# Rows of maxima and first inputs issued by ScalarE, packed constants, register loads moved, and a new order of the steps, in a decoder layer with two attentions and routed experts

## The chip, the cores and the metric

The kernel runs on one core of a Trainium2 chip. TensorE multiplies matrices into PSUM banks, VectorE (DVE), ScalarE (ACT) and GpSimd (POOL) work on tiles in SBUF and PSUM, and SyncE (SP) issues DMA transfers. POOL and ScalarE can issue transfers too. Each engine runs its own instructions in order, and semaphores tie them together. The metric is the time of one execution in microseconds, lower is better.

## The reference

A post-norm decoder layer on x of shape (8, 256, 256), float32, with a context of (8, 77, 192) and its mask. In short:

```
x = layernorm(x + self_attention(x))       # 16 query heads, 4 key/value heads of 64, rotary positions, softmax, Wo, bo
x = layernorm(x + cross_attention(ctx, x)) # 4 heads of 64; keys are 77 masked context rows and the 256 own rows;
                                           # layernorm of ctx and of x first, rms norm of queries and keys
logits = x @ gate_w.T                      # 8 experts
w, sel = top_k(logits, 2); w = softmax(w)
x = layernorm(x + sum_e w_full[:, e] * (x @ expert_w[e].T))
```

In the cross-attention x is normalized again, though it already comes from a layer norm: `ln = layernorm(latents, ln_l_g, ln_l_b)`.

## The kernel before

Batch by batch (8 batches of 256 rows, two tiles of 128) the work is cut into steps. A step's name begins with its stage: `a_` self-attention, `b_` cross-attention, `c_` gate and experts, `s_` the routed experts. For batches 0 to 5 the rows go to their two experts by routing: POOL scatters them to a region per expert in DRAM, and after the last batch's self-attention 32 tiles of 128 rows (16 steps of two) are fetched, multiplied by their expert's weights and put back; POOL gathers the results. Batches 6 and 7 are multiplied by all eight experts (`c_expert`, `c_acc`).

A float32 product is made of three matmuls on a high and a low part (lines 701 to 703, 802 to 804). The high part is copied by ScalarE, the low part made by VectorE or POOL.

The order of all steps on each engine is written by hand in the table `ORDER`, as words such as `7.a_mrow:3/A`: batch 7, step `a_mrow` of group 3, into PSUM bank A. Each engine executes its list; every step waits for the semaphores of what it needs, and a step that fills a bank waits for the one that emptied it.

The row of maxima: for a group of four heads, VectorE takes the maximum of the scores per query (`a_mx`, line 1396), TensorE transposes these (`a_mrow`, line 756), ScalarE copies them negated to `mrow` (`a_neg`, line 1057). SP sends them as one more row of the queries' tile `t`, in two transfers, one for each tile of 128 rows (`a_row`, line 659). The second matmul of each score (line 767) has that row among its 65, so that the maximum is subtracted by the product. `a_scores` waits for the row ahead of its first matmul (line 766). The cross-attention does the same once a batch (`b_neg`, `b_row` at line 674, `b_scores` at line 894). Group and batch together give 40 rows.

On SP's list: weights (`w_load`), inputs (`a_ldx`, `a_ldn`, `b_ldc`), three transfers of `consts` (identity, cosines, sines), 13 of `gains`, four of `s_consts`, then the rows, copies to DRAM, and in the routed stage `s_pad` (for each of eight experts a register is loaded from `pad_at`, and 128 rows of `bo` are written behind the expert's last row, lines 604 and 605), `s_get` (register from `row_of`, fetch of a tile, lines 618 and 619) and `s_put`.

The routed stage on TensorE: `s_turn` transposes the two tiles of a step (line 972), `s_mm` multiplies them; ahead of each tile's six matmuls it loads the column of the expert's weights into a register (line 979). Two lines of each:

```
col = nc.tensor.value_load(col_of[0:1, 2 * i + j:2 * i + j + 1], min_val=0, max_val=(E - 1) * D)
r_hi, r_lo = (w[:, bass.ds(col + at, D)] for w in (w_hi, w_lo))
```

Layer norms: VectorE takes the statistics (`stats`, line 1346 on), POOL the root (line 1248), VectorE applies both (line 1356). `b_ln` takes the statistics of the once normalized `x1` for the second normalization, `b_z` applies them. In the last batch `b_res` adds the residual (`xr`), `b_st` and `b_x2` normalize it to `x`, which TensorE turns (line 716) for the gate.

## Time and profile before

| | |
|---|---|
| runs, us | 649.93, 654.71, 648.71 (median 649.93) |
| profiled execution, us | 650.21, span 648.4 |
| TensorE's mean granted clock | 0.975 |
| busy us (share) | PE 596.8 (92%), DVE 517.0 (80%), ACT 361.2 (56%), POOL 232.9 (36%) |
| chain that ended last | PE 75%, DVE 12%, issue 5%, ACT 3% |
| transfers of `mrow` to `t` | 64, 2 KB each |

A row of a timeline gives the start of an instruction, its duration, and in brackets how long its engine stood idle before it and what ended that. "issue" stands for time that no recorded work explains. A queue such as SPq lists the instructions that issue transfers, not the transfers.

### The profile page before, as it was taken

The numbers are of one execution on the slowest core, as the hardware profiler recorded it, in microseconds if no ns is written. First come the engines' busy times: TensorE is split into PE (matmuls) and PEld (weight loads), VectorE is DVE, ScalarE is ACT, GpSimd is POOL, SyncE is SP. The second block draws the span as 40 slices with busy tenths as digits, with TensorE's granted clock in tenths as the row PEclk, the third lists the DMA queues.
The fourth block names the chain that finished last, engine by engine and source line by source line (L and its number), as shares of the span: only waits on it lengthen the run. The fifth ranks groups of instructions, "written<-read, shape, count | busy, mean of one in ns | idle before, by whom it ended". The sixth has DMA issues, their size and how long they took to land.

```text
span 648.4 us, 13392 instructions
## 1 busy us (share of the span) xinstructions
PE 596.8 (92%) x4688; PEld 565.5 (87%) x4688; DVE 517.0 (80%) x1278; ACT 361.2 (56%) x694; POOL 232.9 (36%) x225
## 2 busy tenths in 40 slices
PE   3799999999999999999999999999999799989673
PEld 3689899999999899999999999989998688888673
DVE  3875797789879898989898889788989673676787
ACT  3786467358745684577367646764568224662100
POOL 5773342224213354324332433240534101314661
PEclk9899999999999999999999999999999799999958
DMA  5640010001000010000010000000001334342442
GB/s 149 192 156 2 3 32 3 2 17 38 2 1 27 13 50 33 25 16 18 35 34 6 18 33 18 23 17 1 34 22 35 115 99 131 109 138 83 129 131 81
DMA packets 32769, 33.54 MB, mean 52 GB/s; under 512 B 7256, under 2 KB 29184, under 8 KB 32704
## 3 DMA queue, kind: packets, MB, share of 16 engines
q1 hardware_dynamic: 30400, 26.40, 13.3%
q0 software_dynamic: 2304, 6.29, 2.9%
q8 instruction: 39, 0.64, 0.4%
q14 instruction: 26, 0.21, 0.1%
HBM read 20.46 MB, written 12.06 MB: 50 GB/s over the span
## 4 chain that ended last, share of the span: by engine, by line
PE 75%; DVE 12%; issue 5%; ACT 3%; POOL 2%; SPq 2%; DMA 1%; POOLq 0%; DVEq 0%; ACTq 0%
PE bank_B L779 3%; PE bank_Y L802 2%; PE bank_A L779 2%; PE bank_Y L804 2%; PE bank_C L779 2%; PE bank_Y L803 2%; PE bank_G L779 2%; DVE mx L1396 2%; PE bank_D L779 2%; PE bank_B L910 2%; PE bank_E L779 2%; PE bank_A L701 1%; ACT t L1049 1%; PE bank_F L779 1%; POOL prob L1293 1%
## 5 line engine op out<-in xcount | busy, mean ns | idle before, releaser
L1227 POOL TENSOR_TENSOR rot_c<-rot_c,rot_s 128x512 f32<-128x512 f32 x40 | 52.8, 1320 | 108.6 <-DVE rot_s L1379 107.9
L802 PE MATMUL bank_Y<-w_hi,att_hi 128*128 128x256 f32 x128 | 37.6, 293 | 0.0
L1273 POOL TENSOR_TENSOR ri<-ss,half_neg 128x8 f32<-128x8 f32 x16 | 26.1, 1645 | 27.8 <-DVE ss L1461 27.6
L803 PE MATMUL bank_Y<-w_lo,att_hi 128*128 128x256 f32 x128 | 35.8, 280 | 0.0
L804 PE MATMUL bank_Y<-w_hi,att_lo 128*128 128x256 f32 x128 | 35.8, 280 | 0.0
L1293 POOL DMA_INDIRECT prob<-ys,row_at x24 | 23.6, 982 | 29.9 <-DMA ys<-rot_s 21.5
L779 PEld LDWEIGHTS bank_B<-val,prob 128*128 128x128 f32 x224 | 26.3, 192 | 1.2 <-ACT prob L1064 1.0
L779 PE MATMUL bank_B<-val,prob 128*128 128x65 f32 x224 | 27.0, 274 | 0.0
L1248 POOL TENSOR_TENSOR rs_a<-ve_a,half_neg 128x2 f32<-128x2 f32 x8 | 5.7, 716 | 59.2 <-DVE ve_a L1352 59.2
L802 PEld LDWEIGHTS bank_Y<-w_hi,att_hi 128*128 128x128 f32 x128 | 24.1, 188 | 0.2
L803 PEld LDWEIGHTS bank_Y<-w_lo,att_hi 128*128 128x128 f32 x128 | 24.2, 189 | 0.0
L701 PE MATMUL bank_A<-w_hi,x_hi 128*128 128x256 f32 (+1 forms) x44 | 14.4, 328 | 10.5 <-POOL x_lo L1222 9.9
L804 PEld LDWEIGHTS bank_Y<-w_hi,att_lo 128*128 128x128 f32 x128 | 24.1, 188 | 0.0
L1290 POOL DMA_INDIRECT xs<-x,row_at x12 | 11.8, 985 | 28.7 <-DVE row_at L1610 25.9
L1211 POOL TENSOR_TENSOR w_lo<-arena,w_hi 128x1024 fp32r<-128x1024 f32 (+1 forms) x9 | 19.5, 2179 | 7.2 <-ACT w_hi L1008 7.1
L779 PE MATMUL bank_G<-val,prob 128*128 128x65 f32 x176 | 21.0, 272 | 0.0
L779 PEld LDWEIGHTS bank_G<-val,prob 128*128 128x128 f32 x176 | 20.5, 192 | 0.0
L1049 ACT ACTIVATE t<-bank_G 64x512 fp32r<-64x512 f32 x28 | 16.5, 591 | 5.8 <-PE bank_G L716 5.6
L701 PEld LDWEIGHTS bank_A<-w_hi,x_hi 128*128 128x128 f32 x44 | 9.6, 219 | 11.2 <-issue 11.2
L1049 ACT ACTIVATE t<-bank_B 64x512 fp32r<-64x512 f32 x28 | 16.6, 592 | 4.3 <-PE bank_B L716 3.8
L1049 ACT ACTIVATE t<-bank_C 64x512 fp32r<-64x512 f32 x28 | 16.6, 592 | 3.5 <-PE bank_C L716 3.1
L1064 ACT ACTIVATE prob<-bank_D 128x512 f32<-128x512 f32 x20 | 12.0, 600 | 10.4 <-PE bank_D L767 10.3
(846 smaller groups left out, 2455.6 us busy)
## 6 DMA issues: line engine op xcount, KB each, us to landing
k<-xs SPq DMA_DIRECT2D x32, 128.0 KB, 2.1
ys<-rot_s SPq DMA_DIRECT2D x16, 256.0 KB, 2.2
x_t<-x_t_dram SPq DMA_DIRECT2D x8, 256.0 KB, 2.8
x_n<-x_dram SPq DMA_DIRECT2D x8, 256.0 KB, 2.7
arena<-ex_dram SPq DMA_DIRECT2D x4, 512.0 KB, 3.8
arena<-q_dram SPq DMA_DIRECT2D x2, 512.0 KB, 4.8
arena<-o_dram SPq DMA_DIRECT2D x2, 512.0 KB, 6.6
t<-mrow SPq DMA_DIRECT2D x64, 2.0 KB
```

The lines of the kernel that those rows point to most:

```text
L701: mm(o, l_hi, r_hi, start=start, stop=False)
L779: ins_ = mm(o[:, c:c + VW], prob[p][:, jt, h * N + it * P:h * N + (it + 1) * P], val[:, jt, g, :], start=(jt == 0), stop=(jt == NT - 1))
L802: mm(o, l_hi, r_hi, start=(g == 0 and it == 0 and p == 0), stop=False, skip_group_check=True)
L803: mm(o, l_hi, r_lo, start=False, stop=False, skip_group_check=True)
L804: ins_ = mm(o, l_lo, r_hi, start=False, stop=(g == HKV - 1 and p == 1), skip_group_check=True)
L910: ins_ = mm(o[:, c:c + VW], probx[0:m, jt, h * N + it * P:h * N + (it + 1) * P], valx[0:m, jt, 2 * p + h, :], start=(jt == 0), stop=(jt == ...
L1049: ins_ = run(dst[:, heads, :], src, ACT.Copy)
L1211: ins_ = tt(dst(w_lo), staged, dst(w_hi), ALU.subtract)
L1227: tt(rot[n % 2], rot[n % 2], rot_s[n % 2][:].rearrange("p t h d -> p (t h) d"), ALU.add).then_inc(done["a_rot"], 1)
L1273: tt(ri[n][:], ss[n][:], half_neg[:], ALU.pow).then_inc(done["b_ri"], 1)
L1293: return nc.gpsimd.indirect_dma_start(dst, None, rows, bass.IndirectOffsetOnAxis(ap=at, axis=0))
L1396: v.tensor_reduce(mx[g % 2][:, :, h], o[:, :].rearrange("p (t n) -> p t n", t=NT), AX.X, ALU.max).then_inc(done["a_mx"], 1)
```

## The change

- `a_row` and `b_row` move from SP to ScalarE's list; each is one transfer of eight rows (4 KB) instead of two of four. The maxima are stored head by head (`mx`) to allow it. ScalarE waits for its own copy first.
- `a_first` (the first `x_t`), `consts` (identity, cosines and sines in one tensor `by_row`) and `gains` (two tensors: `same`, the same for all partitions, and `columns`) are issued by ScalarE at its start, four transfers in place of 20 on SP; SP starts with `b_ldc` and then the weights.
- The two registers of a step are loaded at the end of its `s_turn`, one behind the other, not in `s_mm`.
- `s_pad` is eight steps, one for each expert.
- `b_ln` is gone: the second normalization is computed from the first one's mean and variance, with `ve_z` = var * (1 + eps) + eps^2, and `b_z` reads `x_n`. So loads into `x_n` wait for `b_z` also.
- `c_route` is split: `c_top` takes the two largest logits by `max` and frees the gate's bank, `c_route` ranks; `c_w` makes the gates from the rank.
- All lists of `ORDER` are in a new order; TensorE's and POOL's hold the same steps.

SP's list around the last rows (`mrow` to `t`) and the last pad writes (`bo` to `xs`), before:

```order
L605 ISA
L605 DMA xs<-bo 128x256
L604 TENSOR_LOAD pad_at
L604 ISA x2
L605 ISA
L605 DMA xs<-bo 128x256
L659 DMA t_1<-mrow 1x4x128 x2
L618 TENSOR_LOAD row_of
L618 ISA x2
L619 ISA
L619 DMA k_0<-xs 128x256
```

ScalarE's list in the new kernel at the same row, that of group 3 of batch 7:

```order
L1064 ACTIVATE prob<-bank_A 128x512
L1064 ACTIVATE prob<-bank_G 128x512
L1064 ACTIVATE prob<-bank_B 128x512
L1045 ACTIVATE mrow<-bank_F 8x128
L1051 DMA t_1<-mrow 1x8x128
L1127 ACTIVATE t1x<-bank_D,columns 64x2x256 x4
L1064 ACTIVATE prob<-bank_G 128x512
L1064 ACTIVATE prob<-bank_B 128x512
```

The row is issued right behind the copy that it waits for, and the pad writes are on another list.

SP's list at the start, before (after the branch):

```order
L570 DMA arena<-kv_dram 128x2x256
L665 DMA ctx_n<-ctx_dram 77x192
L666 DMA m_u<-mask_dram 128x77
L667 DMA mc_u<-mask_dram 77x1
L646 DMA x_t<-x_t_dram 128x2x256
L570 DMA arena<-q_dram 128x2x512
L570 DMA arena<-kv_dram 128x2x256
L575 DMA ident<-ident_dram 128x128
```

ScalarE's at the start in the new kernel:

```order
L982 DMA x_t<-x_t_dram 128x2x256
L988 DMA same<-same_dram 128x704
L989 DMA columns<-columns_dram 128x11
L985 DMA by_row<-by_row_dram 128x384
L1015 ACT_TABLE_LOAD
L1015 ACTIVATE x_hi<-x_t 128x512
L994 ACTIVATE w_hi<-arena 128x2x256
L994 ACTIVATE w_hi<-arena 128x2x512
L994 ACTIVATE w_hi<-arena 128x2x256
L1090 ACTIVATE cf<-bank_B,columns 128x77
```

The transfer of `x_t` was fifth on SP and is first on ScalarE, with the constants behind it and ahead of ScalarE's first copy; on SP the transfers of `x_t` and of the small tensors stood between those of weights.

TensorE's list at the first routed step (`L865` and, in the new kernel, `L835` are the cross-attention's maxima), before:

```order
L972 MATMUL bank_A<-ident,k_0 128x128 x4
L716 MATMUL bank_G<-ident,att 128x128 x4
L865 MATMUL bank_B<-k1x,t1x 128x256 x2
L865 MATMUL bank_D<-k1x,t1x 128x256 x2
L979 TENSOR_LOAD col_of
L979 ISA x2
L701 ISA
L701 MATMUL bank_F<-w_hi,k_0 128x256
L702 REGISTER_ALU
L702 MATMUL bank_F<-w_lo,k_0 128x256
```

and in the new kernel:

```order
L835 MATMUL bank_B<-k1x,t1x 128x256 x2
L686 MATMUL bank_A<-by_row,att 128x128 x4
L944 MATMUL bank_F<-by_row,k_0 128x128 x4
L947 TENSOR_LOAD col_of
L947 ISA x2
L947 TENSOR_LOAD col_of
L947 ISA x2
L671 ISA
L671 MATMUL bank_D<-w_hi,k_0 128x256
L672 REGISTER_ALU
```

The loads of both halves stand behind the four transposes; the first half of `s_mm` no longer begins with one, and none stands between the halves.

VectorE's list near the last batch's second layer norm, before:

```order
L1352 TENSOR_SCALAR ve_y<-mv_y 128x2
L1356 TENSOR_SCALAR x_n<-x_n,mv_s,rs_s 128x256 x2
L1539 TENSOR_TENSOR xr<-bank_B,xr 128x512
L1356 TENSOR_SCALAR arena<-arena,mv_y,rs_y 128x256 x2
L1346 BN_STATS st_r<-xr 128x6 x2
L1350 BN_AGGR mv_r<-st_r 128x2 x2
L1352 TENSOR_SCALAR ve_r<-mv_r 128x2
L1665 SCALAR_TENSOR_TENSOR x_t<-prob,share,x_t 128x256 x4
L1356 TENSOR_SCALAR x_1<-xr,mv_r,rs_r 128x256 x2
```

and in the new kernel:

```order
L1352 TENSOR_SCALAR ve_y<-mv_y 128x2
L1538 TENSOR_TENSOR xr<-bank_C,xr 128x512
L1356 TENSOR_SCALAR x_n<-x_n,mv_s,rs_s 128x256 x2
L1346 BN_STATS st_r<-xr 128x6 x2
L1350 BN_AGGR mv_r<-st_r 128x2 x2
L1352 TENSOR_SCALAR ve_r<-mv_r 128x2
L1670 SCALAR_TENSOR_TENSOR x_t<-prob,share,x_t 128x256 x4
L1356 TENSOR_SCALAR x_1<-xr,mv_r,rs_r 128x256 x2
```

`xr` (the residual of batch 7) is ahead of `x_n` (an output of a routed batch), and `arena` (the output of batch 6) no longer stands between it and its statistics.

The diff, cut to its core:

```diff
-        7.a_row:1 7.a_ldn 7.b_ldc 5.c_keep 7.a_row:2 0.s_pad 7.a_row:3 0.s_get:0 0.s_get:1 0.s_get:2 0.s_get:3
...
+        2.c_keep 7.a_ldx 5.b_ldc 5.a_ldn 3.c_keep 0.s_back 6.b_ldc 6.a_ldn 4.c_keep 7.a_ldn 7.b_ldc 5.c_keep 0.s_pad:0
+        0.s_pad:1 0.s_pad:2 0.s_pad:3 0.s_pad:4 0.s_pad:5 0.s_pad:6 0.s_pad:7 0.s_get:0 0.s_get:1 0.s_get:2 0.s_get:3
...
+        by_row, same, columns = sb("by_row", [P, P + 2 * NT * DH]), sb("same", [P, E * E + 2 * D + E * FULL + TILES]), sb("columns", [P, 11])
+        ident = by_row[:, 0:P]
+        cos_t, sin_t = (by_row[:, P + n * NT * DH:P + (n + 1) * NT * DH].rearrange("p (t d) -> p t d", t=NT) for n in range(2))
+        before = same[:, 0:E * E].rearrange("p (e f) -> p e f", e=E)
+        bo, xbo = (same[:, E * E + n * D:E * E + (n + 1) * D] for n in range(2))
...
-            def consts(b):
-                for dst, src in ((ident[:], ins["ident"]), (cos_t[:], ins["cos"].rearrange("(t p) d -> p t d", p=P)),
-                                 (sin_t[:], ins["sin"].rearrange("(t p) d -> p t d", p=P))):
-                    sp.dma_start(dst, src).then_inc(c_in, 16)
-
-            def gains(b):
-                for dst, src in ((before[:], ins["before"].partition_broadcast(P)),
-                                 (bo[:], ins["bo"].partition_broadcast(P)),
-                                 (xbo[:], ins["xbo"].partition_broadcast(P)),
-                                 (ln_g[:], ins["ln_g"]), (ln_b[:], ins["ln_b"]),
-                                 (lc_g[:, 0:1], ins["lc_g"][0:P, :]), (lc_g[0:DC2, 1:2], ins["lc_g"][P:DC, :]),
-                                 (lc_b[:, 0:1], ins["lc_b"][0:P, :]), (lc_b[0:DC2, 1:2], ins["lc_b"][P:DC, :]),
-                                 (g_q[0:DH, :], ins["g_q"]), (g_q[DH:P, :], ins["g_q"]),
-                                 (g_k[0:DH, :], ins["g_k"]), (g_k[DH:P, :], ins["g_k"])):
-                    sp.dma_start(dst, src).then_inc(g_in, 16)
-
...
-            def s_pad(b):
+            def s_pad(b, e):
 
                 sp.wait_ge(done["s_edge"], 1)
-                sp.wait_ge(g_in, 13 * 16)
-                for e in range(E):
-                    row = nc.sync.value_load(pad_at[0:1, e:e + 1], min_val=0, max_val=E * REGION - P)
-                    sp.dma_start(xs[bass.ds(row, P), :], bo[:]).then_inc(done["s_pad"], 16)
+                sp.wait_ge(g_in, 2 * 16)
+                row = nc.sync.value_load(pad_at[0:1, e:e + 1], min_val=0, max_val=E * REGION - P)
+                sp.dma_start(xs[bass.ds(row, P), :], bo[:]).then_inc(done["s_pad"], 16)
 
...
-
-            def a_row(b, g):
-                sp.wait_ge(done["a_neg"], nth("a_neg", b, g))
-                sp.nop(nofuse=True)
-                row = t2[g % 2][DH:DH + 1, :, :].bitcast(F32).rearrange("o h (t n) -> o t h n", t=NT)
-                for it in range(NT):
-                    sp.dma_start(row[:, it, :, :], mrow[it * G:(it + 1) * G, :].bitcast(F32)).then_inc(row_in[g % 2], 16)
...
                     ins_ = nc.tensor.transpose(o[:, n * P:(n + 1) * P], xg[i % 2][:, n * P:(n + 1) * P], ident[:])
                 ins_.then_inc(done["s_turn"], 1)
 
+                column[i] = [nc.tensor.value_load(col_of[0:1, n:n + 1], min_val=0, max_val=(E - 1) * D)
+                             for n in (2 * i, 2 * i + 1)]
+
             def s_mm(b, i):
                 pe.wait_ge(done["s_lo"], nth("s_lo", b, i))
                 o = take(("s_mm", b, i))
                 for j in range(2):
-                    col = nc.tensor.value_load(col_of[0:1, 2 * i + j:2 * i + j + 1], min_val=0, max_val=(E - 1) * D)
+                    col = column[i][j]
...
+
+            def a_first(b):
+                nc.scalar.dma_start(x_t[:], ins["x_t"][b].rearrange("(k p) n -> p k n", p=P)).then_inc(done["a_first"], 16)
+
+            def consts(b):
+                nc.scalar.dma_start(by_row[:], ins["by_row"]).then_inc(c_in, 16)
+
+            def gains(b):
+                nc.scalar.dma_start(same[:], ins["same"].partition_broadcast(P)).then_inc(g_in, 16)
+                nc.scalar.dma_start(columns[:], ins["columns"]).then_inc(g_in, 16)
...
             def a_neg(b, g):
                 if (b, g) != (0, 0):
                     n = b * HKV + g - 1
-                    act.wait_ge(row_in[n % 2], (n // 2 + 1) * 16 * NT)
+                    act.wait_ge(row_in[n % 2], (n // 2 + 1) * 16)
                 o = filled("a_mrow", b, g)
                 run(mrow[:, :], o[0:NT * G, 0:P], ACT.Copy, scale=-1.0).then_inc(done["a_neg"], 1)
+
+            def a_row(b, g):
+                act.wait_ge(done["a_neg"], nth("a_neg", b, g))
+                act.nop(nofuse=True)
+                row = t2[g % 2][DH:DH + 1, :, :].bitcast(F32).rearrange("o h (t n) -> o (h t) n", t=NT)
+                nc.scalar.dma_start(row, mrow[:, :].bitcast(F32)).then_inc(row_in[g % 2], 16)
...
                 dve.wait_ge(done["a_res"], nth("a_res", b))
-                stats("a", tiles_of(x_n), P, NT).then_inc(done["a_st"], 1)
+                stats("a", tiles_of(x_n), P, NT)
+
+                v.tensor_scalar(ve["z"][:], mv["a"][:, :, 1], 1.0 + LN_EPS, LN_EPS * LN_EPS, ALU.mult,
+                                ALU.add).then_inc(done["a_st"], 1)
...
-
-            def b_ln(b):
-                dve.wait_ge(done["a_norm"], nth("a_norm", b))
-                stats("z", tiles_of(x1), P, NT).then_inc(done["b_ln"], 1)
 
             def b_z(b):
                 if b == 0:
...
-                normed("z", tiles_of(z), tiles_of(x1), P, NT).then_inc(done["b_z"], 1)
+                normed("z", tiles_of(z), tiles_of(x_n), P, NT).then_inc(done["b_z"], 1)
 
...
+            def c_top(b):
+                o = filled("c_gate", b)
+                link(v.tensor_reduce(lg[:], o[:, 0:NT * 2 * E].rearrange("p (t s e) -> p t e s", t=NT, s=2), AX.X, ALU.add))
+                for it in range(NT):
+                    ins_ = v.max(by_size[:, it, :], lg[:, it, :])
+                link(ins_)
+                v.tensor_tensor(top[:, 2, :], by_size[:, :, 1], by_size[:, :, 0], ALU.subtract).then_inc(done["c_top"], 1)
...
             def c_route(b):
 
+                dve.wait_ge(done["c_top"], nth("c_top", b))
...
                 other = lg[:].unsqueeze(2).to_broadcast([P, NT, E, E])
+                link(v.tensor_tensor(eq[:], other, own_l, ALU.is_equal))
                 v.tensor_tensor(gt[:], other, own_l, ALU.is_gt)
-                link(v.tensor_tensor(eq[:], other, own_l, ALU.is_equal))
                 link(v.tensor_tensor(eq[:], eq[:], before[:].unsqueeze(1).to_broadcast([P, NT, E, E]), ALU.mult))
                 link(v.tensor_tensor(gt[:], gt[:], eq[:], ALU.add))
-                link(v.tensor_reduce(rank[:], gt[:], AX.X, ALU.add))
+                ins_ = v.tensor_reduce(rank[:], gt[:], AX.X, ALU.add)
                 if b < NS:
-                    v.tensor_scalar(chosen[b % 2][:], rank[:], 1.0, None, ALU.is_le)
-                v.tensor_scalar(sel0, rank[:], 0.0, None, ALU.is_equal)
-                link(v.tensor_scalar(sel1, rank[:], 1.0, None, ALU.is_equal))
-                v.tensor_reduce(top[:, 0, :], lg[:], AX.X, ALU.max)
-                link(v.tensor_tensor(gate[:], lg[:], sel1, ALU.mult))
-                link(v.tensor_reduce(top[:, 1, :], gate[:], AX.X, ALU.add))
-                v.tensor_tensor(top[:, 2, :], top[:, 1, :], top[:, 0, :], ALU.subtract).then_inc(done["c_route"], 1)
+                    link(ins_)
+                    v.tensor_scalar(sel[:, b, 0], rank[:], 0.0, None, ALU.is_equal)
+                    v.tensor_scalar(sel[:, b, 1], rank[:], 1.0, None, ALU.is_equal)
+                    ins_ = v.tensor_scalar(chosen[b % 2][:], rank[:], 1.0, None, ALU.is_le)
+                ins_.then_inc(done["c_route"], 1)
 
```

## Rows read from the trace of the kernel before

**Rows 1.** Stretches; columns: us, length, busy us (instructions) of PE, PEld, DVE, ACT, POOL, clock.
```profile
80.00:160.00 80.00, 79.65 (x624) 75.45 (x624) 67.84 (x150) 49.30 (x95) 24.72 (x23) 0.98 0.06 17
400.00:480.00 80.00, 79.73 (x648) 76.06 (x647) 68.44 (x177) 48.64 (x97) 25.61 (x27) 1.00 0.06 20
507.00:511.00 4.00, 0.00 (x0) 0.00 (x0) 3.84 (x8) 0.00 (x0) 0.00 (x0) 0.82 0.29 99
511.30:516.20 4.90, 4.87 (x15) 4.02 (x16) 0.76 (x3) 2.61 (x5) 0.00 (x0) 0.50 0.35 94
520.00:560.00 40.00, 36.67 (x286) 33.51 (x285) 23.04 (x59) 17.77 (x36) 5.98 (x9) 1.00 0.37 114
560.00:600.00 40.00, 35.92 (x287) 33.79 (x287) 25.17 (x63) 19.05 (x35) 11.14 (x11) 1.00 0.36 112
```

**Rows 2.** TensorE's waits: bank and line <- releaser: us in total, times, longest.
```profile
PE bank_A L701 <- POOL x_lo L1222: 9.9, 1, 9.9
PE bank_A L716 <- DVE x L1356: 7.0, 1, 7.0
PE bank_G L716 <- POOL rot_c L1227: 1.9, 1, 1.9
PE bank_B L701 <- DVE z_lo L1533: 1.5, 1, 1.5
PE bank_C L766 <- DMA t<-mrow: 0.9, 1, 0.9
PE bank_A L894 <- issue: 0.8, 1, 0.8
PE bank_B L894 <- issue: 0.8, 1, 0.8
```

**Rows 3.** Timeline of TensorE, 511 us; columns: start, us, instruction, idle before it.
```profile
511.33 0.77 PE L766 MATMUL bank_D<-t,k 128*128 128x512 f32 x1 [4.67 <-issue]
```

**Rows 4.** Timeline of ScalarE: the start, and 504 us.
```profile
7.23 0.63 ACT L1027 ACTIVATE x_hi<-x_t 128x512 fp32r<-128x512 f32 x1 [2.92 <-DMA x_t<-x_t_dram]
15.02 0.42 ACT L1090 ACTIVATE cf<-bank_B,lc_b,lc_g 128x77 f32<-128x77 f32 x1 [4.83 <-DMA g_k<-g_k_dram]
503.88 0.27 ACT L1057 ACTIVATE mrow<-bank_A 8x128 fp32r<-8x128 f32 x1
```

**Rows 5.** Timeline of SP's queue: the start, and 500 to 511 us.
```profile
0.74 0.46 SPq L570 DMA_DIRECT2D arena<-kv_dram  x1
2.58 0.37 SPq L646 DMA_DIRECT2D x_t<-x_t_dram  x1
11.49 0.60 SPq L586 DMA_DIRECT2D g_k<-g_k_dram  x1
500.66 8.16 SPq L605 DMA_DIRECT2D xs<-bo  x8
508.92 1.30 SPq L659 DMA_DIRECT2D t<-mrow  x2
```

**Rows 6.** Line 659, the two halves of a row, duration in ns: min/median/max.
```profile
L659 SPq DMA_DIRECT2D t<-mrow x64: 572/573/715, 30.3 to 509.6; - x64
```

**Rows 7.** Timeline of POOL, the start.
```profile
5.78 0.52 POOL L1205 MEMSET w_lo<- 64x512 f32 x1
8.46 1.28 POOL L1222 TENSOR_TENSOR x_lo<-x_t,x_hi 128x512 fp32r<-128x512 f32 x1
18.16 2.18 POOL L1227 TENSOR_TENSOR rot_c<-rot_c,rot_s 128x512 f32<-128x512 f32 x1 [1.24 <-DVE rot_s L1379]
```

**Rows 8.** Line 979, the value loads on TensorE's queue, ns: min/median/max.
```profile
L979 PEldq TENSOR_LOAD <-col_of x32: 296/302/605, 522.5 to 585.4; - x32
L979 PEldq FUSED_REGOPS  x32: 151/151/165, 523.0 to 585.8; - x32
```

**Rows 9.** Timeline of VectorE near the last batch's second layer norm.
```profile
613.18 0.74 DVE L1356 TENSOR_SCALAR x_n<-x_n,mv_s,rs_s 128x256 f32<-128x256 f32 x2 [0.79 <-POOL rs_s L1248]
615.08 0.74 DVE L1346 BATCH_NORM_STATS2 st_r<-xr 128x6 f32<-128x256 f32 x2
```

More of the change, by code:

```diff
@@ L421, in build @@
         val = sb("val", [P, NT, HKV, VW])
-        mx = [sb(f"mx{i}", [P, NT, G]) for i in range(2)]
+        mx = [sb(f"mx{i}", [P, G, NT]) for i in range(2)]
         mrow, mrow_b = sb("mrow", [NT * G, P], F32R), sb("mrow_b", [NT * HX, P], F32R)
@@ L667, in b_ldc @@
                 sp.dma_start(mc_u8[:], ins["mask"][b].rearrange("(n o) -> n o", o=1)).then_inc(done["b_ldc"], 16)
-            def b_row(b):
-                sp.wait_ge(done["b_neg"], nth("b_neg", b))
-                sp.nop(nofuse=True)
-                row = t2x[DH:DH + 1, :, :].bitcast(F32).rearrange("o h (t n) -> o t h n", t=NT)
-                for it in range(NT):
-                    sp.dma_start(row[:, it, :, :], mrow_b[it * HX:(it + 1) * HX, :].bitcast(F32)).then_inc(done["b_row"], 16)
             def c_out(b):
@@ L1355, in normed @@
                 for t in range(tiles):
-                    ins_ = v.tensor_scalar(dst[t], src[t], mv[n][0:rows, t, 0:1], rs[n][0:rows, t:t + 1],
+                    ins_ = v.tensor_scalar(dst[t], src[t], mv["a" if n == "z" else n][0:rows, t, 0:1], rs[n][0:rows, t:t + 1],
                                            ALU.subtract, ALU.mult)
@@ L1560, in c_route @@
             def c_route(b):
+                dve.wait_ge(done["c_top"], nth("c_top", b))
                 if b >= 2 and b - 2 < NS:
                     dve.wait_ge(done["c_count"], nth("c_count", b - 2))
-                o = filled("c_gate", b)
-                sel0, sel1 = (sel[:, min(b, NS), n] for n in range(2))
-                link(v.tensor_reduce(lg[:], o[:, 0:NT * 2 * E].rearrange("p (t s e) -> p t e s", t=NT, s=2), AX.X, ALU.add))
                 own_l = lg[:].unsqueeze(3).to_broadcast([P, NT, E, E])
@@ L1732 @@
         "ex": i["L0_ffn_expert_w"].transpose(2, 0, 1).reshape(D, E * D), "gate": i["L0_ffn_gate_w"].T,
-        "bo": i["L0_attn_bo"], "xbo": i["L0_xattn_bo"],
-        "ln_g": i["L0_xattn_ln_l_g"].reshape(KC, P).T, "ln_b": i["L0_xattn_ln_l_b"].reshape(KC, P).T,
-        "lc_g": i["L0_xattn_ln_x_g"].reshape(DC, 1), "lc_b": i["L0_xattn_ln_x_b"].reshape(DC, 1),
-        "g_q": i["L0_xattn_qn_g"].reshape(DH, 1), "g_k": i["L0_xattn_kn_g"].reshape(DH, 1),
         **tables(),
     }
+    arrays["same"] = np.concatenate([arrays.pop("before").reshape(-1), i["L0_attn_bo"], i["L0_xattn_bo"],
+                                     arrays.pop("from_row"), arrays.pop("tile_no")])
+    two = [i[f"L0_xattn_ln_l_{n}"].reshape(KC, P).T for n in "gb"]
+    two += [np.pad(i[f"L0_xattn_ln_x_{n}"], (0, KC * P - DC)).reshape(KC, P).T for n in "gb"]
+    arrays["columns"] = np.concatenate([*two, *(np.tile(i[f"L0_xattn_{n}n_g"], 2).reshape(P, 1) for n in "qk"),
+                                        arrays.pop("lane")], 1)
     nc = bacc.Bacc("TRN2", target_bir_lowering=False, num_devices=1, dynamic_dma_scratch_size=2048)
```

568 lines of the change are left out of this document (287 added, 281 removed).

## The prediction

> **What bounds the kernel now.** The table of stretches comes first: for each engine the busy time in a stretch, then TensorE's granted clock. From 80 to 160 us TensorE is busy 79.65 of 80 us and VectorE 67.84, ScalarE 49.30 [rows 1]; from 400 to 480 us 79.73. So six sevenths of the span go by TensorE's own work, whose instructions the change leaves as they are, and time can be won only where TensorE stands still. From 520 to 600 us, the stage of the routed experts, it is busy 36.67 and 35.92 of 40 us each, so 7.4 us are lost against 0.35 before.
>
> The list of TensorE's waits says where the rest is [rows 2]: 9.9 us until the first matmul, 1.9 us soon after it for a rotated query, 7.0 us near the end for the second layer norm of the last batch, twice 0.8 us at line 894, the first scores of the cross-attention, and 1.5 us for `z_lo` of the last batch. The longest in the body is one of 4.67 us at 511.33 in line 766, a score matmul, "issue" [rows 3]: TensorE waited for a semaphore that no engine's work explains. The queues give its cause. ScalarE had copied the negated maxima of that group by 504.15 (503.88 + 0.27) [rows 4], but SP was issuing the eight pad writes from 500.66 for 8.16 us, and sent the two halves of the row only at 508.92 [rows 5]. Scores of a group wait for their row. After it TensorE runs at 0.50 of its clock from 511.3 to 516.2 [rows 1], 1.2 GHz instead of 2.4, having stood idle before.
>
> **The change part by part.** The profiled execution took 650.21 us (span 648.4), 0.3 above the median of three runs, 649.93. I sum against 650.2.
>
> *The stall at 506 us.* The row goes out from ScalarE straight behind its copy; SP's pad writes no longer stand ahead of it. One issue on SP lasts 573 ns [rows 6], and from the end of the second (508.92 + 1.30 = 510.2) to TensorE's start were 1.1 us. With one issue at 504.2 the row would be there by about 506.0 (504.2 + 0.6 + 1.1), before TensorE had run out at 506.66. That removes 4.7 us. The half clock behind it goes too: 4.9 us at half speed are 2.4 us of loss. Next in line is VectorE, busy 3.84 of the 4 us from 507 to 511 [rows 1] with maxima and divisions, which the new order has to have spread. **-7.1** (bounds 0, if all of it moves, and -7.1).
> Here a rule speaks against the change. The Trainium skill, "DMA: Bandwidth & Descriptors", section "Issuing engines are not separate DMA queues", says that starting DMAs from several engines saves only the sequencer's time to initiate them, "which is usually small relative to the DMA itself". By it this term would be the one issue saved, 0.6 us, and the sum about 6.5 us worse; the row of 8.16 us of pure issue shows a place where it is not small.
>
> *The two rows of the cross-attention* in the expert stage stood behind the gathers on SP. TensorE waited 0.8 us for each [rows 2]. They leave SP too: **-1.3** (0 to -1.6).
>
> *The start.* The first matmul (9.88) waits for POOL's `x_lo`, 8.46 + 1.28 [rows 7], that for ScalarE's `x_hi` at 7.23 [rows 4], that for `x_t`, the fifth issue on SP at 2.58, 4.65 us before [rows 5]. Sent as ScalarE's first, at about 0.74 like SP's first, it is there at 5.4; `x_hi` ends at 6.0. POOL's fills end at 5.78 + 0.52 = 6.30, then `x_lo`: 7.6, first matmul 7.7, so -2.2. The weights go out three issues later than before, at the 0.46 us of an issue ((2.58 - 0.74) / 4) 1.4 us, for which there is room. The gains: ScalarE stood 4.83 us until 15.02 for the last of 13 transfers, issued at 11.49 [rows 4, 5], and with it the copies of keys and queries; now they are two transfers before 3 us. The wait of 1.9 us for `rot_c` (POOL, 18.16 + 2.18 [rows 7]) mostly goes with it. **-4** (-1, if POOL or a weight takes the place of `x_t`, to -7, where a half clock behind that wait goes too).
>
> *The registers.* Each of 32 `value_load`s costs TensorE's queue 302 + 151 ns [rows 8], 0.45 us; the 3.3 and 4.1 us lost from 520 to 600, less the 1.6 above, leave 5.8 for them and all else, 0.18 per load: the matmuls queued ahead cover 0.27 of each. The change puts both loads of a step together behind four short transposes. If the cover is found twice, at the first load and while the transposes run, a pair leaves 0.90 - 0.54 = 0.36 us, as two loads do now. Put ahead of the wait for `s_lo` they may fill time that was idle anyway. **-1** (-5.8, all hidden, to +4, where each pair finds cover once only: 16 x (0.90 - 0.27) = 10.1, less 5.8).
> The rule that would make it -5.8: the Trainium skill, "TensorE: Matmul & The Clock Gate", Specifications, gives TensorE's queue as 64 deep; by it the loads would run far ahead of the array and the kernel would take 630 us. The rows don't bear that out as they stand, since 0.18 us per load show with dozens of matmuls written ahead.
>
> *The end.* TensorE's 7.0 us [rows 2] go until `x` of the last batch is normalized. VectorE stands 0.79 us for `rs_s` ahead of `x_n` (613.18), with `xr`, which is ready, behind it; then another batch's `arena`, an operation of `x_n`'s form and length (0.74 for two), then `st_r` at 615.08 [rows 9]. In the new order `xr` is first and that `arena` behind `x`: `st_r` starts about 1.2 us sooner, but 0.65 comes back where VectorE is the bound to the end. `b_ln` (0.74 of statistics as in the row of `st_r`, and the aggregation and scaling behind it; I estimate 1.3 us a batch) is gone from the path to `z_lo`, for which TensorE waited 1.5. **-1.8** (0 to -4).
>
> *The middle.* Forty rows on ScalarE: one issue each, which the trace does not show there. Below: the 0.57 us of SP. Above: 0.9, issue plus the end of its own copy (0.27), for which it now stands [rows 4, 6]. Five rows a batch are 3 to 4.5 us more on ScalarE per 80 us, against 30 us in which it is idle. In return a row is one issue sooner, which nobody waited for: in all of the body only 0.9 us stand for a row [rows 2]. VectorE loses 10 us of work, none of it where TensorE waits. **0** (-3 to +36, all forty on TensorE's path at 0.9; I take 0, as TensorE's 0.35 us idle in 80 is nearest).
> The split of pads into steps, the moves of routing off `c_gate`'s bank, and the packed tables later used: no instruction on TensorE, covered by the same saturated stretch; without the cover they would cost under 1 us.
>
> Sum: -7.1 - 1.3 - 4 - 1 - 1.8 = -15.2, so **635.0 us**, 2.3% faster.
>
> **The rivals.**
> *ScalarE's issues become TensorE's waits* (slower). At each row ScalarE stands 0.6 to 0.9 us, and what follows (exponentials of the scores, copies of the turned queries) frees banks that TensorE fills next, in a stretch in which it has no slack. For it: TensorE is 99.6% busy, so any delay that isn't covered counts in full. Against: ScalarE is idle 38% there. The gain is eaten at 15.2 / 40 = 0.38 us of TensorE's time per row; at 0.6 us the time is 650.2 - 15.2 + 24 = 659. Chance 0.07.
> *The stall only moves*: at 507 to 511 VectorE was busy 96%, and TensorE stops for a maximum or a division instead. The 7.1 us stay: 642. Chance 0.15.
> *The loads are hidden*: TensorE's queue runs far enough ahead at the new place: 650.2 - 14.2 - 5.8 = 630. Against it, 0.18 us per load show now. Chance 0.13.
> *The start stays*: the chain is held by weights or POOL, and the 1.9 us stay: 638 to 639. Chance 0.09.
> *The change does little*: both the stall and the start stay, or half of the gain is lost to the first rival: 643 to 648. Chance 0.06.
> The forecast itself, 629 to 641: 0.50.
>
> **How the numbers follow.** 635 is the likeliest case. The range 625 to 646 takes in the hidden loads with a full start below and the moved stall above, and leaves out the slower case and part of the one in which the change does little. About 1% (6.5 us) is what a measurement can tell from no change. Faster by more: 0.50 + 0.15 + 0.13 + 0.09, less 0.06 of these that may end above 643.4, is 0.81. Within 1%: 0.06 + 0.06 = 0.12. Slower: 0.07.
>
> **What would show it.** The first matmul at 7.7; no wait over 1 us for `rot_c`; at line 767's rows no "issue" wait over 1 us and a clock of 1.00 from 500 to 520; the stretches from 80 to 480 as before, at over 79 us busy or more of 80, with ScalarE 3 to 5 us of issue fuller; gaps at the loads of about 0.36 us a pair; the waits at the cross-attention's first scores under 0.3 us; the last long wait 5 to 6 us. It would be wrong if the stretches in the middle hold fewer matmuls each, or if a VectorE wait of some us stands near 507.

## The result, and the profile after

The changed kernel takes 642.95 us (median of 4 runs, 640.93 to 646.22), the kernel before 649.91 beside it: a ratio of 0.9887 with a 95% interval of 0.9849 to 0.9925. Timed again later it gave 641.17, ratio 0.9868 (0.9824 to 0.9912). So it is faster by 1.1 to 1.3%, some 7 to 8.5 us, where 15.2 were forecast. The profiled execution took 642.69 us, span 640.8, mean clock 0.975 as before; the working below is in this span, 7.6 us shorter. Here and below a median is over all runs of a kernel, and a ratio leaves out runs more than 1.5% above its fastest.

The page's busy times, after:

```profile
PE 595.0 (93%) x4688; PEld 564.5 (88%) x4688; DVE 506.9 (79%) x1234; ACT 360.3 (56%) x694; POOL 231.7 (36%) x225
```

VectorE has lost 10 us of work, as forecast, TensorE's matmuls are the same 4688. Those of TensorE's waits after on which the account rests (bank and line <- releaser: us in total, times, longest), against [rows 2]:

```profile
PE bank_A L671 <- DVE w_lo L1341: 11.6, 1, 11.6
PE bank_A L686 <- DVE x L1356: 5.3, 1, 5.3
PE bank_C L749 <- ACT prob L1064: 1.3, 1, 1.3
PE bank_A L736 <- DMA t<-mrow: 1.3, 1, 1.3
PE bank_B L864 <- issue: 1.1, 1, 1.1
PE bank_D L736 <- issue: 1.0, 1, 1.0
```

The wait of 4.7 us is gone. The first one, meant to shrink, has grown from 9.9 to 11.6 us, and its releaser is another one. The stretches after (columns as in [rows 1]):

```profile
0.00:80.00 80.00, 62.93 (x452) 58.27 (x453) 50.53 (x101) 48.96 (x91) 43.22 (x42) 0.96 0.31 101
80.00:160.00 80.00, 77.83 (x605) 72.59 (x604) 65.60 (x138) 47.78 (x92) 24.84 (x23) 1.00 0.06 16
80.00:480.00 400.00, 397.41 (x3192) 377.90 (x3191) 335.94 (x802) 247.16 (x478) 134.80 (x127) 1.00 0.07 21
480.00:520.00 40.00, 39.49 (x291) 37.51 (x290) 33.84 (x94) 24.07 (x50) 13.61 (x13) 0.91 0.16 55
520.00:600.00 80.00, 75.41 (x624) 72.07 (x623) 51.70 (x126) 38.67 (x74) 22.38 (x25) 1.00 0.41 126
```

and the same of the kernel before:

```profile
0.00:80.00 80.00, 63.84 (x463) 59.30 (x463) 52.30 (x106) 50.14 (x93) 45.71 (x43) 0.98 0.33 101
80.00:480.00 400.00, 398.40 (x3217) 381.03 (x3218) 345.01 (x837) 248.78 (x482) 134.63 (x128) 1.00 0.07 21
480.00:520.00 40.00, 34.40 (x251) 31.32 (x250) 31.84 (x89) 22.39 (x43) 11.74 (x11) 0.91 0.18 61
520.00:600.00 80.00, 72.59 (x571) 67.29 (x570) 48.21 (x121) 36.81 (x71) 17.12 (x19) 1.00 0.37 113
```

In a saturated kernel the number of matmuls begun in a stretch tells more than busy time, in which short gaps and the half clock hide. At 0.124 us each (400 us over 3217) the counts make this ledger, in which the matmuls' sizes are taken as alike. The last column is the same working from a second trace of the changed kernel (`after_again`, span 638.9), with 457, 3205, 286 and 614 matmuls in the four stretches:

| until | matmuls ahead (+) or behind (-) | us | time of this stretch | forecast | second trace |
|---|---|---|---|---|---|
| 80 us | -11 | 1.4 behind | +1.4 | -4 | +0.7 |
| 480 us | -36 | 4.5 behind | +3.1 | 0 | +1.5 |
| 520 us | +4 | 0.5 ahead | -5.0 | -7.1 | -4.3 |
| 600 us | +57 | 7.1 ahead | -6.6 | -2.3 | -5.3 |
| end | | 7.6 ahead | -0.5 | -1.8 | -2.1 |

Two traces of one program differ by up to 1.6 us in an entry, so smaller differences between kernels say nothing. The sum falls short by half, and by no single term: the front lost where it should have gained, and the routed stage gained more than was forecast.

### The profile page after: what moved, and what is told of

It reads as the page before. It is cut to its first block, busy times and chain, and to the rows that moved or that the text cites. A ratio compares the mean times of both kernels' runs of the same rounds, so it can differ in the third digit from the quotient of the medians.

```text
span 640.8 us, 13294 instructions
## 1 busy us (share of the span) xinstructions
PE 595.0 (93%) x4688; PEld 564.5 (88%) x4688; DVE 506.9 (79%) x1234; ACT 360.3 (56%) x694; POOL 231.7 (36%) x225
## 4 chain that ended last, share of the span: by engine, by line
PE 81%; DVE 8%; POOL 4%; issue 4%; DMA 1%; ACT 0%; POOLq 0%; SPq 0%; DVEq 0%; ACTq 0%
PE bank_C L749 3%; PE bank_E L749 3%; POOL prob L1293 3%; PE bank_B L749 3%; PE bank_Y L772 3%; PE bank_Y L773 2%; PE bank_Y L774 2%; PE bank_F L749 2%; PE bank_D L749 2%; PE bank_G L749 2%; PE bank_A L749 2%; PE bank_D L880 2%; PE bank_A L880 2%; DVE mx L1396 2%; PE bank_A L686 2%
## 5 line engine op out<-in xcount | busy, mean ns | idle before, releaser
L1290 POOL DMA_INDIRECT xs<-arena,row_at x12 | 11.9, 993 | 38.8 <-DVE row_at L1615 36.0
L1037 ACT ACTIVATE t<-bank_A 64x512 fp32r<-64x512 f32 x36 | 21.3, 591 | 8.2 <-PE bank_A L686 7.5
L749 PE MATMUL bank_C<-val,prob 128*128 128x65 f32 x176 | 22.4, 282 | 1.3 <-ACT prob L1064 1.3
L749 PEld LDWEIGHTS bank_C<-val,prob 128*128 128x128 f32 x176 | 21.6, 200 | 1.6 <-ACT prob L1064 1.5
L749 PE MATMUL bank_E<-val,prob 128*128 128x65 f32 x176 | 22.5, 285 | 0.0
L749 PEld LDWEIGHTS bank_E<-val,prob 128*128 128x128 f32 x176 | 22.2, 205 | 0.3
L671 PE MATMUL bank_A<-w_hi,x_hi 128*128 128x256 f32 (+1 forms) x28 | 8.8, 315 | 11.9 <-DVE w_lo L1341 11.6
L749 PE MATMUL bank_G<-val,prob 128*128 128x65 f32 x160 | 19.1, 273 | 0.0
L1248 POOL TENSOR_TENSOR rs_c<-ve_c,half_neg 77x1 f32<-77x1 f32 x8 | 4.4, 549 | 40.3 <-DVE ve_c L1352 40.3
L1037 ACT ACTIVATE t<-bank_C 64x512 fp32r<-64x512 f32 x24 | 14.2, 592 | 7.9 <-PE bank_C L686 7.7
```

The source lines that it names most:

```text
L749: ins_ = mm(o[:, c:c + VW], prob[p][:, jt, h * N + it * P:h * N + (it + 1) * P], val[:, jt, g, :], start=(jt == 0), stop=(jt == NT - 1))
L1037: ins_ = run(dst[:, heads, :], src, ACT.Copy)
L1290: return nc.gpsimd.indirect_dma_start(rows, bass.IndirectOffsetOnAxis(ap=at, axis=0), src, None)
```

## The experiments

Kernels named with "changed" start from the changed kernel, the others from the kernel before. Ratios are to the kernel before, with 95% intervals. The intervals of the kernels down to `a_rows_sp` overlap that of the changed kernel itself: what their edits do is read from the traces, and their differences in time to it are not shown.

**Changed, keys' weights first** (`a_kv_first`).

```diff
-        0.b_ldc 0.w_load:0 0.w_load:1 0.w_load:2
+        0.w_load:0 0.b_ldc 0.w_load:1 0.w_load:2
```

> The changed kernel with one edit: SP sends the first weights (keys and values, 256 KB) before the context's three transfers, as the kernel before did. Theory A (the start was lost because these weights go out fourth, into engines that already carry x_t and the packed constants): they land by about 4 to 5 us instead of 10.1, the first matmul moves from 11.58 to 7.5 to 8.5 us, and the time falls by 3 us against the changed kernel, to about 640. Rival (the packed constants' 544 KB fill the engines, whoever goes first): first matmul still over 10 us, time unchanged.

641.45 us, 0.9851 (0.9781 to 0.9920); first matmul at 10.48. Of the changed kernel ScalarE's copy of these weights:

```profile
10.17 0.63 ACT L994 ACTIVATE w_hi<-arena 128x512 fp32r<-128x512 f32 x1 [5.56 <-DMA arena<-kv_dram]
```

and of this one:

```profile
5.23 0.61 ACT L994 ACTIVATE w_hi<-arena 128x512 fp32r<-128x512 f32 x1
```

and VectorE's instructions around the low part of the same weights in this one:

```profile
8.83 0.20 DVE L1449 TENSOR_SCALAR m_neg<-m_u 128x77 f32<-128x77 uint8 x1 [8.83 <-DMA mc_u<-mask_dram]
...
9.75 0.68 DVE L1341 TENSOR_TENSOR w_lo<-arena,w_hi 128x512 fp32r<-128x512 f32 x1
```

The weights came 5 us sooner, so half of theory A holds. But `w_lo` stands in VectorE's list behind the context's mask, whose transfer landed at 8.83. Both expectations missed VectorE's order: through it the first matmul waits for the context's transfers too, and not only for `x_t` and the weights. In the changed kernel the mask landed as late (8.94), but the weights were later still.

**Changed, gains later** (`a_gains_late`).

```diff
-        0.a_first 0.gains 0.consts 0.a_xhi 0.w_high:0 0.w_high:1
+        0.a_first 0.consts 0.a_xhi 0.w_high:0 0.gains 0.w_high:1
```

> The changed kernel with one edit: ScalarE issues the two transfers of the gains (352 KB broadcast and the columns) behind its first copy of weights instead of ahead of it; SP's order stays. Theory A (order of issue of the weights): the first matmul stays near 11 us. Rival (the constants' volume): the weights land 3 to 4 us sooner, first matmul 8 to 9 us, the time falls by 2 to 3 us. The context's scaling needs the gains at 14.8 us, so nothing else should move.

642.91 us, 0.9868 (0.9793 to 0.9944); first matmul at 9.46, the copy of the weights at 8.05 instead of 10.17. So the gains' 352 KB ahead of them delay them by 2 us; with SP's order changed instead they came 5 us sooner. Both theories hold in part. The transfers of the first 20 us fit this. Median us from issue to landing, before, then after:

```profile
arena<-kv_dram SPq DMA_DIRECT2D x2, 256.0 KB, 4.3
```

```profile
arena<-kv_dram SPq DMA_DIRECT2D x2, 256.0 KB, 8.6
same<-same_dram ACTq DMA_DIRECT2D x1, 352.0 KB, 5.7
```

**Changed, four edits of order** (`a_best`). Beside the two above, the gate's weights as in the next one, and on VectorE:

```diff
-        0.b_cln 0.w_lo:0 0.b_cn
+        0.w_lo:0 0.b_cln 0.b_cn
```

> The changed kernel with four edits of order: on SP the keys' weights first, on ScalarE the gains behind the first weights and the gate's weights behind the second group's queries, on VectorE the low part of the first weights ahead of the context's mask and statistics, which waited for a transfer that landed at 8.8 us when the weights had been split at 5.8. Theory A (the first matmul waits for VectorE's order as much as for the transfer): the first matmul at 7.0 to 8.0 us, no half clock at 38 us, 650.2 - 16 = 634 to 636. Rival (another transfer takes its place): first matmul over 9.4 us and 637 to 639.

639.40 us, 0.9836 (0.9771 to 0.9900). The first matmul begins at 8.18, and now, as the prediction had it, behind POOL's `x_lo`. Of the 3.4 us won there against the changed kernel little stays: against the next kernel, which has the gate's edit alone and starts at 10.94, it is 2.8 us ahead at the start, 1.3 at SP's load of an `x_t` at 77 us, 0.7 at the one at 131 us, and nothing at the end (spans of 635.1 and 635.0). So the prices that the prediction and this expectation put on the start were not right: what is won ahead of the first matmul is lost again behind it. What takes it back was not tested.

**Changed, gate's weights later** (`a_wgate_late`, timed again as `a_wgate_again`).

```diff
-        0.a_exp:0:0:0 0.a_exp:0:0:1 0.a_exp:0:1:0 0.w_gate 0.a_exp:0:1:1 0.a_neg:1 0.w_high:9 0.a_row:1 0.a_hi:2
+        0.a_exp:0:0:0 0.a_exp:0:0:1 0.a_exp:0:1:0 0.a_exp:0:1:1 0.a_neg:1 0.w_high:9 0.a_row:1 0.a_hi:2 0.w_gate
```

> The changed kernel with one edit: ScalarE's copy of the gate's weights (which waited 2.3 us for VectorE at 36.7 us) stands behind the next group's queries, no longer ahead of the fourth exponential of the first scores. Theory: that wait ended in TensorE's 1.29 us stop at 37.7 and the half clock from 38 to 45.5 us; without it TensorE does not stop there, the clock stays 1.00, and the time falls by 3 to 5 us. Rival (the clock falls anyway, from the idle stretches between 24 and 32 us): at most 1.3 us.

> The changed kernel with the gate's weights copied later, timed again in more rounds beside the changed kernel itself. Theory A (5 us from TensorE's stop at 37.7 us and the half clock behind it): 637 to 639, 4 to 6 us under the changed kernel. Rival (the first timing caught a lucky clock): within 2 us of it.

637.76 us, 0.9791 (0.9728 to 0.9854), and again 639.55, 0.9847 (0.9811 to 0.9884), where the changed kernel on the same chip had 641.17. The changed kernel's TensorE in 38 to 45 us and in 492 to 499:

```profile
38.00:45.00 7.00, 7.00 (x29) 5.81 (x29) 4.07 (x9) 4.10 (x7) 3.64 (x2) 0.53 0.62 222
492.00:499.00 7.00, 7.00 (x37) 7.00 (x37) 4.33 (x17) 4.11 (x9) 0.00 (x0) 0.53 0.01 3
```

and this kernel's, in the second place 6 us earlier as its work is:

```profile
38.00:45.00 7.00, 7.00 (x50) 6.14 (x49) 5.54 (x12) 6.89 (x15) 6.01 (x3) 1.00 0.56 198
486.00:493.00 7.00, 7.00 (x65) 6.96 (x66) 6.30 (x23) 4.71 (x10) 0.00 (x0) 1.00 0.01 3
28.00:33.00 5.00, 4.44 (x18) 3.91 (x19) 4.92 (x8) 3.57 (x9) 5.00 (x4) 0.66 0.28 80
```

"Busy 7.00 of 7.00" in both, yet 29 matmuls against 50, and 37 against 65, at about half the clock: the stop of 1.29 us at 37.7 us is gone, and TensorE stays at 2.4 GHz in these stretches. But the last line shows a half clock at another place, 28 to 33 us (0.66, and 0.66 again in this kernel's second trace), where the changed kernel's clock was 1.00. It costs 1.7 us (5 us at 0.66), against the 3.4 us lost from 38 to 46 us. So the expectation's rival, that the clock falls anyway, is half right. Nor does the stop alone bring the half clock: with the gains later and the gate's weights in their old place (`a_gains_late`) TensorE stops alike and the clock stays full:

```profile
PE bank_C L749 <- ACT prob L1064: 1.2, 1, 1.2
```

```profile
38.00:45.00 7.00, 6.17 (x40) 4.89 (x38) 5.22 (x11) 5.96 (x10) 5.20 (x3) 1.00 0.49 182
```

The second half clock, at 492 us, has no such stop ahead of it, and in this kernel's second trace part of it is back, at 0.79 over 490 to 498 us. What sets either off stays open. In time the edit is worth 1.6 us in the pair timed together and 5 us in the other comparison; both point the same way, but the intervals overlap, and neither the theory's 5 us nor the direction is shown.

**Changed, once more** (`after_again`), no edit.

> The changed kernel itself, for the comparison on one chip and a second trace of its clock. Theory A (the half clocks at 38 and 492 us belong to its order): both are there again, 642 to 644. Rival (they fall where they fall): at least one is missing or elsewhere, with the time lower or higher by 1.7 or 3.4 us for each piece.

641.17 us, 0.9868 (0.9824 to 0.9912). In its trace the clock is 0.76 over 38 to 45 us, half the loss, and again down from 490 to 498:

```profile
38.00:45.00 7.00, 7.00 (x37) 5.67 (x38) 5.13 (x10) 5.42 (x9) 3.67 (x2) 0.76 0.58 202
490.00:498.00 8.00, 8.00 (x45) 8.00 (x45) 4.58 (x18) 4.71 (x10) 0.00 (x0) 0.57 0.01 3
```

The places recur, their length does not: from 38 to 46 us the loss is 1.7 us here and was 3.4 us in the first trace. Between two runs of one program that difference alone is 1.7 us.

**Changed, rows on SP** (`a_rows_sp`). The two functions move back to SP, one transfer each, at the places where they stood in time.

```diff
-                nc.scalar.dma_start(row, mrow[:, :].bitcast(F32)).then_inc(row_in[g % 2], 16)
+                sp.dma_start(row, mrow[:, :].bitcast(F32)).then_inc(row_in[g % 2], 16)
...
+        5.c_keep 7.a_row:2 0.s_pad:0 0.s_pad:1 7.a_row:3 0.s_pad:2 0.s_pad:3
```

> The changed kernel with the 40 rows back on SP, one transfer each, placed in SP's list where they stood in time (the last one of the self-attention behind two pad writes at most). Theory A (ScalarE's 25 us of issue are covered by its idle time): the time is that of the changed kernel within 1.5 us, TensorE's busy time from 160 to 480 us the same. Rival (they cost TensorE something in the middle): the stretch from 80 to 480 us is over 3 us shorter here and the time below 640.

645.12 us, 0.9907 (0.9870 to 0.9944).

```profile
80.00:480.00 400.00, 397.52 (x3198) 378.47 (x3197) 336.36 (x805) 247.97 (x480) 134.67 (x127) 1.00 0.07 21
520.00:560.00 40.00, 35.54 (x279) 33.63 (x278) 20.97 (x53) 18.97 (x39) 5.53 (x8) 0.96 0.40 125
```

In the middle TensorE begins 6 matmuls more than in the changed kernel, 0.7 us, and 7 fewer than in that kernel's second trace: forty issues on ScalarE have no cost that can be seen, theory A on this point. The time is 2 to 4 us over the changed kernel's, outside theory A's 1.5. The trace has the loss in the routed stage: 279 matmuls from 520 to 560 where the changed kernel has 304, 3.1 us, of which the clock of 0.96 is 1.6. A first wait of 1.0 us for a fetched tile is new; the wait at the cross-attention's first scores is 1.1 us in both kernels, so the row of the cross-attention is not what is lost.

This kernel also bears on the stall at 506 us. SP issues the row between pad writes:

```profile
505.46 1.78 SPq L589 DMA_DIRECT2D xs<-same  x2
507.34 0.73 SPq L644 DMA_DIRECT2D t<-mrow  x1
509.33 6.68 SPq L589 DMA_DIRECT2D xs<-same  x6
```

ScalarE's copy of that row ended at 507.11, and from 480 to 520 us TensorE begins 292 matmuls (291 in the changed kernel) and has no wait for it. So in the new order the stall is gone with the row on either queue, as long as it does not stand behind all eight pads.

**Changed, rows in two transfers** (`a_rows_two`).

```diff
-                nc.scalar.dma_start(row, mrow[:, :].bitcast(F32)).then_inc(row_in[g % 2], 16)
+                for n in range(2):
+                    nc.scalar.dma_start(row[:, n * G:(n + 1) * G], mrow[n * G:(n + 1) * G, :].bitcast(F32)).then_inc(row_in[g % 2], 16)
```

> The changed kernel with each row sent as two transfers of four, 80 issues on ScalarE instead of 40, 25 us more of ScalarE's queue. Theory A (ScalarE's issues are covered): within 1.5 us of the changed kernel, 642 to 644. Rival (they are not): at 0.38 us a row it costs 15 us, 658; at 0.1 us a row 4 us, 647.

650.95 us (648.88 over the runs that the ratio takes), 0.9959 (0.9911 to 1.0006): most of the gain is gone, 0.1 to 0.2 us for each added issue.

```profile
80.00:480.00 400.00, 394.53 (x3150) 373.16 (x3151) 331.97 (x794) 241.35 (x467) 132.84 (x125) 1.00 0.07 20
```

42 matmuls fewer than the changed kernel, 5.2 us or 0.13 us for each added issue, near the rival's lower price. The first forty issues are covered, the next forty are not. A row is also complete one issue later here, and no run separates that from ScalarE's time.

**Rows on ScalarE alone** (`b_rows_act`). The kernel before, each row issued by ScalarE behind its copy.

```diff
-        5.a_row:0 5.a_ldn 5.a_row:1 5.b_ldc
+        5.a_ldn 5.b_ldc
...
+        5.a_neg:0 5.a_row:0
```

> The kernel before with one part of the change alone: the 40 rows are issued by ScalarE, each straight behind its copy and as one transfer of eight; all else, SP's pad writes at 500.7 us among it, stays. Theory A (row and pads each need to be early, which only two queues give): the 4.7 us wait at 511 and its half clock of 3.4 us go, the fetches start as before or sooner, no wait of 7.5 us for a fetch as with the row merely moved ahead on SP; 642 to 643. Rival (the forty issues cost ScalarE's followers in this order, whose waits do not stand behind other steps): 646 to 650 with over 3 us more lost between 80 and 480.

651.64 us (649.60 over the runs that the ratio takes), 1.0016 (0.9977 to 1.0055): nothing gained.

```profile
80.00:480.00 400.00, 396.53 (x3188) 377.72 (x3187) 341.15 (x831) 245.10 (x474) 133.40 (x126) 1.00 0.07 21
480.00:520.00 40.00, 38.13 (x295) 35.44 (x294) 36.86 (x99) 25.84 (x52) 13.32 (x13) 0.97 0.19 62
```

The stall did go: from 480 to 520 TensorE begins 295 matmuls instead of 251, 5.5 us. But in the old order of steps the forty issues cost 29 matmuls, 3.6 us, in the middle; the two other kernels with the old order and the rows on SP (`b_row_first`, `b_loads_turn`) begin 3222 and 3216 there, so this is more than their spread. The trace's span is 2.9 us shorter, the median is not shorter.

**The last row ahead of the pads** (`b_row_first`).

```diff
-        7.a_row:1 7.a_ldn 7.b_ldc 5.c_keep 7.a_row:2 0.s_pad 7.a_row:3 0.s_get:0
+        7.a_row:1 7.a_ldn 7.b_ldc 5.c_keep 7.a_row:2 7.a_row:3 0.s_pad 0.s_get:0
```

> The kernel before with one word moved: on SP the last row of the self-attention goes out ahead of the eight pad writes. Nothing else differs. Theory A (the stall at 506 us was SP's issue, worth 4.7 us of waiting and a half clock of 3.4 us, by the clock of the rows 1.7 lost twice): 650.2 - 8 = 642. Rival (the stall only moves, to VectorE or to the fetches, which start no sooner): 646 to 650. A middle way: the wait goes and the clock falls elsewhere: 645.

651.90 us, 1.0035 (0.9999 to 1.0072). The rival holds in full; the time is even above its range. TensorE:

```profile
519.99 1.11 PE L972 MATMUL bank_F<-ident,k 128*128 128x128 f32 x4 [7.52 <-DMA k<-xs]
```

and SP's queue:

```profile
503.42 1.19 SPq L659 DMA_DIRECT2D t<-mrow  x2
505.97 8.58 SPq L605 DMA_DIRECT2D xs<-bo  x8
```

The row now goes first, and the pad writes, at 500.66 before [rows 5], begin at 505.97. The fetches stand behind them, and TensorE waits 7.52 us for the first. In the old order, with the row ahead of all pads or behind all of them, one of the two is late; the row between pads was tried only in the new order.

**Register loads back in the multiplying step** (`a_loads_in_mm`).

```diff
-                column[i] = [nc.tensor.value_load(col_of[0:1, n:n + 1], min_val=0, max_val=(E - 1) * D)
-                             for n in (2 * i, 2 * i + 1)]
...
-                    col = column[i][j]
+                    col = nc.tensor.value_load(col_of[0:1, 2 * i + j:2 * i + j + 1], min_val=0, max_val=(E - 1) * D)
```

> The changed kernel with the register loads back in the multiplying step, one ahead of each half. The stage from 520 to 600 us took 7.4 us of idle time before and 4.6 after the change. Theory A (the loads at the end of the transposes fill time in which TensorE's queue would wait for VectorE anyway): that stage loses 2 to 4 us again and the kernel takes 645 to 647. Rival (what the stage gained came from the rows that left SP's queue and the fetches that go sooner): the stage is as in the changed kernel within 0.7 us.

648.43 us, 0.9971 (0.9938 to 1.0005): this one edit takes back most of the gain, 5.5 to 7 us.

```profile
520.00:600.00 80.00, 72.11 (x563) 66.20 (x562) 44.98 (x108) 38.19 (x73) 17.55 (x19) 1.00 0.38 114
```

563 matmuls in the stage against 624, 61 or 7.6 us (6.3 against the second trace's 614). Theory A, and more of it than its 2 to 4 us.

**The loads alone** (`b_loads_turn`). The same edit the other way round, in the kernel before.

> The kernel before with another part alone: both register loads of a step at the end of its transposes. Theory A (they fill waiting time, 5 us as the changed kernel without it lost): the stage from 520 to 600 us takes 3 to 5 us less, 645 to 647. Rival (the gain needs the new order of steps around it): 649 to 651.

649.32 us, 0.9996 (0.9965 to 1.0027). The seven kinds of "issue" waits at line 701, 5.2 us over 15 times before, are down to one:

```profile
PE bank_F L701 <- issue: 0.3, 1, 0.3
```

So the loads are nearly hidden here too. What became of it, from 520 to 600 us and within that:

```profile
520.00:600.00 80.00, 74.87 (x581) 71.92 (x581) 49.77 (x127) 37.25 (x71) 18.39 (x20) 0.94 0.37 115
536.00:547.00 11.00, 10.71 (x53) 10.27 (x52) 1.99 (x4) 2.98 (x6) 0.04 (x1) 0.53 0.27 86
```

Busy time is up by 2.3 us, but for 11 us the clock is at 0.53, a loss of 5.2 us, and only 10 matmuls more are done. In the changed kernel the stage runs at 1.00. The other runs fell alike: their mean granted clock is 0.966 in the median, that of the kernel before beside them 0.974. The kernel before took some 5.5 us more when its mean clock was 0.962 instead of 0.974; on that scale 0.008 is 3.7 us, an estimate, most of what the expectation had promised. Why the clock falls there stays open.

## Why the prediction was wrong, step by step

**The start** (forecast -4, measured +1.4 by 80 us) is the step that failed outright. Its working for `x_t` held: `x_hi` ended at 4.6 us, sooner than the 6.0 of the forecast, and POOL's fills held `x_lo` to 7.65, as it said. The error was that the weights go out 1.4 us later, "for which there is room". ScalarE's copy could read them only 8.1 us after their issue (2.08 to 10.17), where it had been 2.9 us (0.74 to 3.68): 256 KB of `x_t` and 352 KB of `same` were issued ahead of them and 192 KB of `by_row` 0.1 us behind, and with `same` behind them they came 2.1 us sooner. VectorE's list, with the mask at 8.94 ahead of `w_lo`, would have held the first matmul to 10.5 even so, as `a_kv_first` shows. The Trainium skill, "DMA: Bandwidth & Descriptors", section "Issuing engines are not separate DMA queues", says that transfers started by different engines interleave on the same 16 DMA engines; the trace agrees, with a median of 8.6 us against 4.3 for the two `kv_dram` transfers. The prediction weighed that section for the stall, where it did not decide, and not for the start, where it did. The rival "The start stays", held by weights or POOL, had a chance of 0.09 and was too mild: the start got later. The second half of the term missed too: the wait for `rot_c` fell from 1.9 to 0.6 us, but ScalarE's `w_gate`, in the new order ahead of an exponential, stopped TensorE at 37.7 us, and a half clock from 38 to 46 us followed, longer than the one from 21 to 25 us before. That the stop brought it is not shown, as `a_gains_late` has the stop without it.

**The middle** (0, measured +3.1, in the second trace +1.5). ScalarE's issues are at most 0.7 us of it, by the kernel with the rows on SP; one issue lasts 627 ns there, within the bounds. The larger part stands between 80 and 160 us, 605 matmuls against 624 [rows 1], with small waits of the new order, among them 1.0 us at line 736, the first scores of a group (0.9 with the rows on SP). With the gate's weights later, and nothing else changed, that stretch has 627 and 624 matmuls, so most of its loss hangs on what the start left behind and not on the rows; how, stays open. The first rival, that ScalarE's issues become TensorE's waits, had 0.07. It did not come true for forty issues in the new order; it did for eighty, and for forty in the old order.

**The stall at 506** (-7.1, measured -5.0). The wait of 4.7 went. That the row's place behind the pads was its cause is shown: with the rows alone on ScalarE it goes too, 5.5 us. That a second queue is needed is not, as in the new order the row on SP between pads does as well. The half clock behind it went and came back at 492 to 499, so the 2.4 us were not won: the new one, 7 us at 0.53 with TensorE busy throughout, costs 3.3. That the stall could merely move was right to fear, but where it moved (`b_row_first`) it was not to VectorE: it was to the fetch behind the pads. The changed kernel's pads begin at 506.59, no earlier than the 505.97 of that kernel, and yet TensorE has no long wait for a fetch: it begins 291 matmuls from 480 to 520 us against 251, as the new order gives it other work there.

**The register loads and the cross-attention's rows** (-2.3, measured -6.6). This was mis-sized the other way. The loads at the end of the transposes are nearly hidden: "issue" waits at the first line of a product fell from 5.2 us over 15 times to 1.2 over 3, and putting the loads back costs 6.3 to 7.6 us. So the rival of hidden loads, at 0.13, came true. The Trainium skill, "TensorE: Matmul & The Clock Gate", gives in its first table a queue 64 deep for TensorE; the trace agrees with what the prediction drew from it for this place, with no gap between a step's two halves at 554.8 us. My objection, 0.18 us lost per load with dozens of matmuls written ahead, counted matmuls over the whole list; it is better to look at what stands directly ahead of the load and between it and its use. Ahead of the second load of a step stood one half of six matmuls; the new place has a step's wait for its low parts between load and use. That this is why it is hidden is read from the order, and no run varied the place further. The rows of the cross-attention were over-valued: TensorE still waits 1.1 us at line 864, once, where it waited 0.8 us twice.

**The end** (-1.8, measured -0.5). The wait for `x` fell from 7.0 to 5.3 us and that for `z_lo` from 1.5 to 0.5, but one of 1.4 us at line 686 for `arena` is new; in the second trace it falls ahead of 600 us, and the entry is -2.1. From the turn of `x` to the end it is 30.1 us after (640.8 - 610.7) and was 29.6: the deferred `arena` came back where VectorE is the bound, as said.

Range and chances: 642.95 lies in the range of 625 to 646 by luck as much as by the working: start, middle and stall came out 10.6 us worse than forecast, the routed stage 4.3 us better, the end 1.3 us worse. The rivals "The stall only moves" (642) or "The change does little" (643 to 648) would give this time, though neither's mechanism is what happened. The chance of 0.81 for over 1% faster met a gain of 1.1%. No run takes the removed `b_ln`, the split of `c_route` or the new order of steps by itself, so what each is worth is not shown.
